# Adding the local attention mask with four quarter-array products behind a two-column product

## The chip, the cores and the metric

The kernel runs on one core of a Trainium2 chip. The metric is the device time of one execution in microseconds. Five engines work beside each other, each with its own stream of instructions: TensorE (PE in the profile; its weight loads are listed apart, as PEld), VectorE (DVE), ScalarE (ACT), GpSimd (POOL) and SyncE (SP), which here starts all transfers. They wait for one another by semaphores.

## The reference, cut to what matters

The input is x, 4 sequences of 1024 tokens of 128 numbers. A feed-forward part of two local-attention layers runs first, then a global attention, then the same feed-forward part again:

```python
x = x + 0.5 * ffn(layernorm(x))        # two local layers
x = x + attention(layernorm(x))        # global, causal, 16 heads of 8
x = x + 0.5 * ffn(layernorm(x))        # two local layers again

# one local layer, 8 heads of 64, windows of 64 tokens
q, k = rotary_xpos(l2norm(q) * qs, l2norm(k) * ksc)
bk, bv = look_around(bk), look_around(bv)       # own window and the one before
sim  = einsum('bhwid,bhwjd->bhwij', bq, bk)
mask = (i < j) | (i > j + WINDOW) | (j == -1)   # a band; the first window has none before it
attn = softmax(where(mask, -max, sim))
o    = einsum('bhwij,bhwjd->bhwid', attn, bv)
x = x + o @ wo
h = layernorm(shift_token(x)); h = (h @ w1 + b1); x = x + (a * gelu(g)) @ w2 + b2
```

A window of 64 queries sees 128 keys. The mask is the same for every head, sequence and window, except that the first window of a sequence has nothing before it.

## The kernel before, in words

A local layer goes through the sequence in 8 tiles of 128 tokens (two windows). For each tile a step (`step`) runs on every engine; a step has four slots, s = 0 to 3, one for each of the 4 sequences. The stages are skewed: in slot s the projections are those of tile n and sequence s, the scores those of the sequence one slot earlier (so in slot 0 of the last sequence of the tile before), the turned probabilities two slots earlier, the weighting of the values three slots earlier; the gated part behind the attention runs one to two steps later. The two first and the last step of a layer are written out, those between run in a hardware loop with the tile number in a register. Two layers run in a row without a break (16 tiles and a run-out of two steps), once before and once after the global attention: 64 slots with scores each time, 128 in all.

On TensorE a slot has this order, set by the code: `project_qk` and `project_v` (L646, L636), `weigh_values` (L707, quarter or half arrays), `turn_qk` (L659: the rotated q and k of a sequence are transposed into PSUM; k's half waits for `rotk_done` from GpSimd), one piece of the gated part (slot 0 `gate(0)` L719, slot 1 `linear(0)` L726, slot 2 `out_mlp` L736, slot 3 `mean` L754), `scores` (L672 and L677), another piece (slot 0 `gate(1)`), `turn_probs` (L691), another piece (slot 2 `out_attention` L746, slot 3 `variance` L761).

`scores` fills a PSUM tile `ps_s` of 128 partitions by two banks of 512: the partitions are the 2 windows (w) by 64 queries, a bank i holds 4 heads by 128 keys. First the mask is written as a product: the identity matrix `identb` as the 128 by 128 weights, the tile's column of `mask` as the moving operand, repeated for the 4 heads, one product of 512 columns for each bank (L672, bf16). The second of these also carries the wait for `qkt_sb`, which ScalarE raises when it has copied `kT` (L1334). Then 32 products add the scores (L677, f32). Each uses a quarter of the array, 64 rows by 64 columns: the rows are the 64 numbers of a head (i picks the upper or lower half of the partitions of `qT` and `kT`), the columns the 64 queries of window w. `last` of them raises `s_ps`.

VectorE then takes the row maxima (`maxima`, L1033), ScalarE the exponentials (L1356), VectorE their sums (L980) and reciprocals, GpSimd the normalised probabilities (L1500), TensorE their transposes (L691), which ScalarE copies out (`keep_probs`, L1344). ScalarE's own order in a slot is squares of q and k (L1313, `sqk`), copies of v and outputs, inverse norms, copies of `qT` and `kT` (L1330, L1334), GELUs in slot 0 (L1364), `keep_probs`, exponentials. Before `gate(0)` TensorE waits for the normalised `hn` from VectorE (L1100).

`band_mask` builds the mask on the host, one column of 128 keys for each of the 8 tiles; it is loaded once at the start (L464), as are the other constants.

Of the kernel before, what the change touches and what calls it, by code (L numbers as in the profile page):

```python
# [8 lines left out]
BF16 = mybir.dt.bfloat16  # L9
# [4 lines left out]
P = 128  # L14
B, S = 4, 1024
NT = S // P
# [3 lines left out]
PAIRS = FH // 2  # L20
WIN = 64
# [36 lines left out]
def need(eng, count, layer, n, c):  # L58

    v = count.at(layer, n, c)  # L60
    if not isinstance(v, int) or v > count.first:
        eng.wait_ge(count.sem, v)


def program(nc, x, wqkv, qkscale, wo, w1, w2, cols, rope_cos, rope_sin, bandmask, identb_d, identf_d,
            gw, g_cos, g_sin, causal, stack_ones, out):
    ctx = ExitStack()
    with ctx:
        def sb(name, shape, dt=F32):
            return ctx.enter_context(nc.sbuf_tensor(name, shape, dt))  # L70
# [10 lines left out]
        identf = sb("identf", [P, P])  # L81
        identb = sb("identb", [P, P], BF16)
        ones = sb("ones", [P, P])
        mask = sb("mask", [P, NT, P], BF16)
        ropec = sb("ropec", [P, NT, 2, FD])
        ropes = sb("ropes", [P, NT, 2, FD])
        eps = sb("eps", [P, 1])
# [37 lines left out]
        ps_qk, ps_s = ps  # L125
# [61 lines left out]
        qkt_sb = one("qkt_sb", 2 * B)  # L187
# [127 lines left out]
        def item(cur, s, lag):  # L315

            return (back(cur, 0), s - lag) if s >= lag else (back(cur, 1), s - lag + B)
# [286 lines left out]
        def _(pe):  # L604
# [26 lines left out]
            def step(cur):  # L631
# [31 lines left out]
                def scores(s):  # L663

                    tile, b = item(cur, s, 1)
                    if tile is None:
                        return
                    need(pe, exp_done, *tile, b)
                    for i in range(2):
                        if i == 1:  # L670
                            need(pe, qkt_sb, *tile, 2 * b + 2)
                        pe.matmul(ps_s[:, i, :], identb[:], mask[:, bass.ds(tile[1], 1), :].broadcast_to([P, PAIRS, P]),  # L672
                                  start=True, stop=False, skip_group_check=True)
                    for j in range(PAIRS):
                        for w in range(2):
                            for i in range(2):
                                last = pe.matmul(ps_s[w * 64:(w + 1) * 64, i, j * P:(j + 1) * P],  # L677
                                                 qT[i * 64:(i + 1) * 64, b, j, w * 64:(w + 1) * 64],
                                                 kT[i * 64:(i + 1) * 64, b, j, w * WIN:w * WIN + P],
                                                 start=False, stop=(j == PAIRS - 1), skip_group_check=True)  # L680
                    last.then_inc(s_ps.sem, 1)
# [81 lines left out]
                for s in range(B):  # L763
                    if tile0 is not None:
                        project_qk(s)
                        project_v(s)
                    weigh_values(s)
                    turn_qk(s)
                    if s == 0:
                        gate(0)  # L770
                    if s == 1:
                        linear(0)
                    if s == 2:
                        out_mlp()
                    if s == 3:
                        mean()
                    scores(s)
                    if s == 0:
                        gate(1)
                    if s == 1:  # L780
                        linear(1)
                    turn_probs(s)
                    if s == 0:
                        gate(2)
                    if s == 1:
                        linear(2)
                    if s == 2:
                        out_attention()
                    if s == 3:
                        variance()  # L790
# [9 lines left out]
            with pe.Fori(0, B) as b:  # L800
# [11 lines left out]
                for u in range(2):  # L812
                    pe.wait_ge(gz_done, 2 * b + u + 1)
                    pe.wait_ge(gv_sb, 2 * b + u + 1)
                    for i in range(4):
                        last = pe.matmul(psr[:, u, i * P:(i + 1) * P], zs[u][:, i * P:(i + 1) * P], gw_s[:, 4, :],
                                         start=True, stop=True)
# [757 lines left out]
def band_mask():  # L1575

    q = np.arange(P)[:, None, None] % WIN
    w = 2 * np.arange(NT)[None, :, None] + np.arange(P)[:, None, None] // WIN
    c = np.arange(P)[None, None, :]
    seen = (c >= q) & (c <= q + WIN) & ((w > 0) | (c >= WIN))  # L1580
    return np.where(seen, 0.0, -1e30).astype(np.float32)
# [37 lines left out]
```

## Time and profile before

| | |
|---|---|
| median of 3 runs | 2439.52 us (2437.33 to 2440.29) |
| the profiled execution | 2437.66 us, span 2435.5 us |
| TensorE busy, products | 2105.3 us (86% of the span), 16800 |
| TensorE weight loads | 1087.2 us (45%), 16800 |
| VectorE busy | 1677.2 us (69%) |
| ScalarE busy | 1471.3 us (60%) |
| GpSimd busy | 986.5 us (41%) |
| granted TensorE clock, mean | 0.947 of 2.4 GHz |

How to read it: products are pipelined and their recorded times overlap, so the busy time of TensorE is not its time at work; the starts of products say more. A line of the timeline gives the start and the length of a run of like instructions, and in brackets how long the engine was idle before it and what ended that. The granted clock is 1.00 (2.4 GHz) or 0.50 (1.2 GHz) at any time; a number between is a mean over a stretch.

### The profile page before, as it was taken

The page shows a single profiled execution, that of the slowest core. Times are in us where ns is not written, and L with a number is a line of the kernel's source. Part 1 is how long each engine was busy: PE and PEld are TensorE (multiplying, and loading weights), DVE is VectorE, ACT ScalarE, POOL GpSimd, SP SyncE. Part 2 cuts the span into 40 slices and gives each one's busy share as a digit, 9 for nine tenths or more (in the row PEclk, how much of TensorE's full clock was granted, in tenths as well). Part 3 has the DMA queues.
Part 4 walks back from the last instruction along what each step waited for, and adds up shares of the span by engine and source line. Part 5 has one row for each costly group of instructions (what it writes and reads, how often), then busy time and mean ns, then how long its engine had stood idle before and what let it go on. Part 6 is the DMA issues. An engine that isn't in the chain of part 4 may idle for free. (4 is left out here: it accounts for less than half of the span.)

```text
span 2435.5 us, 47172 instructions
## 1 busy us (share of the span) xinstructions
PE 2105.3 (86%) x16800; PEld 1087.2 (45%) x16800; DVE 1677.2 (69%) x1943; ACT 1471.3 (60%) x3182; POOL 986.5 (41%) x861
## 2 busy tenths in 40 slices
PE   4799999999999774999999999768999999999986
PEld 2455555555555332333433433224555555555553
DVE  3777777788777465666666666147777778787882
ACT  4567766766776431366656656436766676677663
POOL 0666666666666121000000000007666566566660
PEclk9899999999999886699999999769999999999997
DMA  3011111111111113011001100011111111111111
GB/s 95 20 23 26 22 22 38 31 32 22 22 22 22 35 42 102 21 40 40 29 34 41 37 27 20 1 30 27 23 22 22 22 40 29 32 22 22 22 25 39
DMA packets 55879, 75.48 MB, mean 31 GB/s; under 512 B 8904, under 2 KB 28188, under 8 KB 55744
## 3 DMA queue, kind: packets, MB, share of 16 engines
q1 hardware_dynamic: 55744, 73.68, 11.6%
q8 instruction: 85, 1.39, 0.2%
q14 instruction: 50, 0.41, 0.1%
HBM read 30.79 MB, written 8.39 MB: 16 GB/s over the span
## 5 line engine op out<-in xcount | busy, mean ns | idle before, releaser
L1185 DVE TENSOR_REDUCE nm<-psr 128x1 f32<-128x640 f32 (+6 forms) x352 | 354.0, 1028 | 169.0 <-PE psr L838 167.4
L1500 POOL TENSOR_TENSOR pr<-pr,psum_e 128x512 f32<-128x512 f32 x256 | 261.6, 1043 | 434.7 <-DVE psum_e L983 434.7
L1513 POOL TENSOR_TENSOR t<-qkn,rope_n 128x512 f32<-128x512 f32 x256 | 392.2, 1553 | 82.1 <-DVE qkn L1005 82.1
L1344 ACT ACTIVATE prT<-psr 128x512 f32<-128x512 f32 x256 | 142.8, 596 | 262.9 <-PE psr L691 261.8
L1356 ACT ACTIVATE pr<-ps,nmax 128x128 f32<-128x128 f32 x1024 | 278.6, 390 | 5.2 <-DVE nmax L1033 4.8
L646 PE MATMUL ps<-wqkv_s,hs 128*128 128x512 f32 x512 | 248.0, 608 | 26.1 <-DVE hs L970 9.1
L1519 POOL TENSOR_TENSOR t<-t 128x512 f32<-128x512 f32 x128 | 221.1, 1727 | 92.8 <-DVE t L1015 84.9
L1427 ACT ACTIVATE y_in<-ps 128x512 f32<-128x512 f32 x320 | 182.4, 596 | 123.6 <-PE ps L861 101.4
L1427 ACT ACTIVATE t<-ps 128x512 f32<-128x512 f32 (+2 forms) x304 | 152.7, 529 | 136.5 <-PE ps L861 103.8
L1033 DVE TENSOR_REDUCE nmax<-ps 128x8 f32<-128x1024 f32 x128 | 156.1, 1219 | 94.7 <-PE ps L677 94.7
L1537 POOL COPY gel<-y_att 128x256 f32<-128x256 f32 x16 | 6.4, 402 | 529.8 <-PE ps L874 529.8
L996 DVE TENSOR_REDUCE ss<-sqk 128x16 f32<-128x1024 f32 x128 | 155.3, 1213 | 94.2 <-ACT sqk L1313 94.2
L1015 DVE TENSOR_TENSOR t<-qkn,rope_n 128x1024 f32<-128x1024 f32 x128 | 196.8, 1537 | 0.1
L1313 ACT ACTIVATE sqk<-ps 128x1024 f32<-128x1024 f32 x128 | 132.6, 1036 | 96.0 <-PE ps L646 96.0
L672 PE MATMUL ps<-mask,identb 128*128 (+1 forms) x256 | 94.0, 386 | 82.5 <-ACT kT L1334 80.5
L646 PEld LDWEIGHTS ps<-wqkv_s,hs 128*128 128x128 f32 x512 | 98.0, 194 | 150.6 <-issue 137.5
L980 DVE TENSOR_REDUCE psum_e<-pr 128x8 f32<-128x1024 f32 x128 | 154.4, 1206 | 12.1 <-ACT pr L1356 12.1
L659 PE MATMUL psr<-identf,t 128*128 128x128 f32 x1024 | 150.1, 284 | 12.6 <-POOL t L1519 9.4
L1005 DVE SCALAR_TENSOR_TENSOR qkn<-rn,ps 128x1024 f32<-128x1024 f32 x128 | 156.0, 1219 | 5.7 <-ACT rn L1322 4.6
L707 PEld LDWEIGHTS psr<-prT,vprev 128*64 128x64 f32 x2048 | 107.8, 138 | 111.4 <-issue 111.4
L691 PE MATMUL psr<-identf,pr 128*128 128x128 f32 x1024 | 147.6, 282 | 11.2 <-POOL pr L1500 10.8
L1024 DVE TENSOR_TENSOR t<-t 128x512 f32<-128x512 f32 x128 | 93.0, 726 | 81.4 <-POOL t L1513 80.4
(152 smaller groups left out, 4296.4 us busy)
## 6 DMA issues: line engine op xcount, KB each, us to landing
vprev<-vown SPq DMA_DIRECT2D x260, 128.0 KB, 2.3
prT<-scratch SPq DMA_DIRECT2D x24, 144.0 KB
pr<-scratch SPq DMA_DIRECT2D x72, 48.0 KB
wqkv_s<-wqkv SPq DMA_DIRECT2D x4, 768.0 KB, 4.5
scratch<-qT SPq DMA_DIRECT2D x24, 128.0 KB, 2.3
scratch<-oT SPq DMA_DIRECT2D x24, 128.0 KB, 2.3
qkn<-scratch SPq DMA_DIRECT2D x20, 144.0 KB
vown<-scratch SPq DMA_DIRECT2D x60, 48.0 KB
```

Source lines behind the costliest of these rows:

```text
L646: last = pe.matmul(ps_qk[:, j, :], hs[:, s, :], wqkv_s[:, j * INNER:(j + 1) * INNER], start=True, stop=True)
L980: dve.tensor_reduce(psum_e[:, b % 2, 0, :], pr[:, b % 2, :, :], axis=AX, op=ALU.add).then_inc(esum_done.sem, 1)
L996: dve.tensor_reduce(ss[:], sqk[:].rearrange("p (h d) -> p h d", d=FD), axis=AX, op=ALU.add).then_inc(ss_red.sem, 1)
L1005: dve.scalar_tensor_tensor(out=qkn[:, u, :].rearrange("p (h d) -> p h d", d=FD), in0=rn[:].unsqueeze(2).broadcast_to([P, 2 * FH, FD]), sca ...
L1015: dve.tensor_tensor(t1[:, u, :].rearrange("p (a h d) -> p a h d", a=2, d=FD), qkn[:, u, :].rearrange("p (a h d) -> p a h d", a=2, d=FD), r ...
L1033: dve.tensor_reduce(nmax[:, b % 2, :], ps_s[:].rearrange("p a (u k) -> p (a u) k", k=P), axis=AX, op=ALU.max, negate=True).then_inc(max_do ...
L1185: dve.tensor_reduce(nm[:, g % 2, heads[0]:heads[0] + len(heads), t], where[:, :, 0:(t + 1) * P] if 2 <= t < 4 else flat, axis=AX, op=ALU.m ...
L1356: last = act.activation(pr[:, u, j, :], ps_s[:, j // 4, (j % 4) * P:(j % 4 + 1) * P], ACT.Exp, bias=nmax[:, u, j:j + 1])
L1427: act.activation(pT(kt, heads, lo, hi), exp_slot(("exp", g, k))[:, 0:len(heads) * (hi - lo)].rearrange("p (c n) -> p c n", c=len(heads)), ...
L1500: pool.tensor_tensor(half, half, psum_e[:, b % 2, 1, 4 * h:4 * h + 4].unsqueeze(2).broadcast_to([P, 4, P]), ALU.mult).then_inc(p_norm.sem, 1)
L1513: pool.tensor_tensor(dst, src, tab, ALU.mult).then_inc(t2_done.sem, 1)
L1519: pool.tensor_tensor(t1[:, u, INNER:], t1[:, u, INNER:], t2[:, u, INNER:], ALU.add).then_inc(rotk_done.sem, 1)
```

## The change

The mask is added by four products, one for each quarter of the array (w by i), with a 64 by 64 corner of the identity as weights and 512 columns. Ahead of them stands one product of two columns on the full array, into the first two columns of `ps_s`, which the first quarter product then writes over; it comes after both waits, that for `exp_done` and that for `qkt_sb`. So no mask product runs before `kT` is there. The mask table has two columns in place of eight, one for the first window of a sequence and one for all others; the choice is made when the program is built, and no register holds its address any more.

```diff
-        mask = sb("mask", [P, NT, P], BF16)
+        mask = sb("mask", [P, 2, P], BF16)
...
                     need(pe, exp_done, *tile, b)
-                    for i in range(2):
-                        if i == 1:
-                            need(pe, qkt_sb, *tile, 2 * b + 2)
-                        pe.matmul(ps_s[:, i, :], identb[:], mask[:, bass.ds(tile[1], 1), :].broadcast_to([P, PAIRS, P]),
-                                  start=True, stop=False, skip_group_check=True)
+                    need(pe, qkt_sb, *tile, 2 * b + 2)
+                    pe.matmul(ps_s[:, 0, 0:2], identb[:], identb[:, 0:2], start=True, stop=True, skip_group_check=True)
+                    for w in range(2):
+                        first = 0 if isinstance(tile[1], int) and tile[1] == 0 and w == 0 else 1
+                        for i in range(2):
+                            half = slice(i * 64, (i + 1) * 64)
+                            pe.matmul(ps_s[w * 64:(w + 1) * 64, i, :], identb[half, half],
+                                      mask[half, first:first + 1, :].broadcast_to([64, PAIRS, P]),
+                                      start=True, stop=False, skip_group_check=True)
...
 def band_mask():
     q = np.arange(P)[:, None, None] % WIN
-    w = 2 * np.arange(NT)[None, :, None] + np.arange(P)[:, None, None] // WIN
+    w = np.arange(2)[None, :, None]
```

## Rows read from the trace of the kernel before

**Rows 1.** The page's 40 slices of the span: the granted clock, in tenths.

```profile
PEclk9899999999999886699999999769999999999997
```

**Rows 2.** Groups of TensorE: name, shape, count, busy us, mean ns, idle before.

```profile
L677 PE MATMUL ps<-kT,qT 64*64 64x128 f32 x4096 | 144.5, 280 | 0.0
...
L672 PE MATMUL ps<-mask,identb 128*128 x160 | 58.3, 385 | 51.1 <-ACT kT L1334 49.7
```

**Rows 3.** Waits of the whole span: waiter, releaser, us in total, times, longest.

```profile
ACT prT L1344 <- PE psr L691: 261.8, 130, 3.9
...
PEld ps L672 <- ACT kT L1334: 148.8, 100, 2.1
...
DVE nmax L1033 <- PE ps L677: 94.7, 67, 2.8
```

**Rows 4.** Timeline of one loop step, slot 2 into slot 3: start us, length.

```profile
264.28 0.66 PE L659 MATMUL psr<-identf,t 128*128 128x128 f32 x4 [0.18 <-POOL t L1519]
...
264.77 2.74 PE L736 MATMUL psr<-act_t,w_s 128*128 128x512 f32 x6
...
267.35 0.60 PE L672 MATMUL ps<-mask,identb 128*128 x2
...
267.88 1.10 PE L677 MATMUL ps<-kT,qT 64*64 64x128 f32 x32
...
269.05 1.23 DVE L1033 TENSOR_REDUCE nmax<-ps 128x8 f32<-128x1024 f32 x1 [2.34 <-PE ps L677]
...
275.20 1.02 ACT L1313 ACTIVATE sqk<-ps 128x1024 f32<-128x1024 f32 x1 [2.38 <-PE ps L646]
```

**Rows 5.** Timeline, slot 0 of a loop step, and gate(0) of an unrolled step.

```profile
241.19 1.13 PE L719 MATMUL psr<-hn,w_s 128*128 128x512 f32 x2 [0.47 <-DVE hn L1100]
...
243.88 0.39 PE L672 MATMUL ps<-mask,identb 128*128 x1 [1.35 <-ACT kT L1334]
...
244.20 1.10 PE L677 MATMUL ps<-kT,qT 64*64 64x128 f32 x32
...
246.83 1.09 ACT L1344 ACTIVATE prT<-psr 128x512 f32<-128x512 f32 x2 [1.01 <-PE psr L691]
...
474.38 1.10 PE L719 MATMUL psr<-hn,w_s 128*128 128x512 f32 x2
```

**Rows 6.** Timeline, behind the scores of slot 1 and of slot 3.

```profile
258.34 0.66 PE L691 MATMUL psr<-identf,pr 128*128 128x128 f32 x4 [0.27 <-POOL pr L1500]
...
280.72 0.63 ACT L1371 ACTIVATE hq<-hc 128x512 f32<-128x512 f32 x1 [1.50 <-DVE hc L1087]
281.38 1.09 ACT L1344 ACTIVATE prT<-psr 128x512 f32<-128x512 f32 x2
```

**Rows 7.** Timeline of TensorE, from half-array products to full-array ones.

```profile
263.23 0.29 PE L707 MATMUL psr<-prT,vown 128*64 128x64 f32 x4
263.44 0.66 PE L659 MATMUL psr<-identf,t 128*128 128x128 f32 x4
```

**Rows 8.** Timeline of TensorE: mask products of slot 2, and scores of one slot 0.

```profile
220.49 0.60 PE L672 MATMUL ps<-mask,identb 128*128 x2
...
1786.75 0.60 PE L672 MATMUL ps<-mask,identb 128*128 x2
...
1810.68 1.99 PE L677 MATMUL ps<-kT,qT 64*64 64x128 f32 x32
...
1835.14 0.60 PE L672 MATMUL ps<-mask,identb 128*128 x2
```

**Rows 9.** Stretches: us, busy us of each engine (instructions), granted clock, DMA share, GB/s.

```profile
92.00:787.00 695.00, 636.59 (x5707) 360.93 (x5706) 547.24 (x597) 481.44 (x1126) 453.17 (x393) 1.00 0.12 26
...
1806.70:1810.10 3.40, 1.63 (x6) 0.44 (x4) 3.27 (x5) 1.91 (x5) 1.05 (x3) 1.00 0.36 77
1810.10:1813.50 3.40, 3.36 (x34) 2.19 (x35) 1.78 (x2) 1.97 (x2) 3.40 (x4) 0.50 0.00 0
```

**Rows 10.** Timeline of TensorE, its first products.

```profile
11.17 1.11 PE L615 MATMUL ps<-identf,prT 128*128 128x128 f32 x4 [11.17 <-DVE hs L938]
```

## The prediction

> **What bounds the kernel now.** I read the page first, for where the local layers lie: the two long stretches of the span in which TensorE's granted clock stands at nine tenths or more [rows 1]. The groups of instructions come next: the mask is 256 products of 128 by 512, the scores are 4096 products on quarter arrays [rows 2]. Then the waits, which say that neither TensorE nor VectorE alone is the bound: ACT waits for transposes of TensorE, VectorE's row maxima wait for the scores in 67 of 128 slots, and the mask's weight load waits for `kT` from ACT 100 times [rows 3]. So the limit is a loop through all engines, and what an edit is worth differs by slot. I therefore followed one repeated step of four slots in the timeline; successive steps start 46.86 us apart (220.49 to 267.35) [rows 4, 8].
>
> Slot s=2. The second half of turn_qk waits for POOL; from there TensorE runs without a gap through w2, two mask products, scores, transposes, wo and the next projection, and ACT's `sqk` of s=3 waits 2.38 us for that projection. VectorE's maxima wait 2.34 us for the scores [rows 4]. Here every TensorE time is on the path.
>
> Slot s=0. gate(0) and the first mask product run while ACT is still making `kT`. TensorE then waits 1.35 us, and the second mask product, scores, gate(1) and the transposes follow; ACT waits 1.01 us for these transposes before the GELU and exponentials that set the next slot [rows 5]. On the path is only what follows `kT`.
>
> Slot s=1 waits for `kT` too, but after its scores the second transposes wait 0.27 us for POOL's `pr` [rows 6]. In slot s=3 the transposes' copy on ACT starts as the instruction before it ends (281.35 to 281.38), and VectorE is busy up to its maxima. Scores that come 0.1 us later or earlier are not what ends last in either.
>
> **The change part by part.** *Where TensorE has no wait (s=2).* w2 starts its six products at 264.77, ends 267.51 and its last one streams until 267.35, when the first mask product begins. The scores begin at 267.88 [rows 4]: 0.53 us, made of two streams of 0.215 us (a group of two lasts 0.60 us against 0.385 us for one [rows 2, 4]) and 0.1 us for going over from the full array to quarters. That 0.1 us is the price of such a change in the other place I looked at too: the 128x64 products end their stream about 263.35 and the next full-array load begins at 263.44 [rows 7]. After the change: one two-column product, one change to quarters at 0.1 us, and four quarter products side by side, 0.215 us. No row has a two-column product or a bf16 quarter product. For the first the bounds are 0, and 0.053 us from the 64-column products, which come 0.027 us apart (x4 in 0.29 us, each 0.223 us); I take 0.025, the nearest row [rows 7]. For the quarters the nearest row is the scores: 32 quarter products in 1.10 us, each 0.269, so 0.027 us from start to start where one alone would need four times that. Four abreast is what they do [rows 2, 4]. The lower end for the four masks is 0.215, the upper is one after the other, 0.86; the nearest row says the lower, with up to 0.08 us of stagger. Sum 0.025 + 0.1 + 0.215 = 0.34 against 0.53: -0.19 us (-0.24 if the scores' first weight load now hides behind the quarters, -0.11 with full stagger). That holds in 28 full slots and the last slot of both phases: 30 x -0.19 = -5.7 us.
>
> *Where TensorE waits for `kT`.* The first mask product was free: `kT` hid it. After the wait stood one product and the change of array, 0.32 us (243.88 to 244.20) [rows 5]. Now stand the two columns, the change of array and the quarters: 0.34. That is +0.02 us (-0.03 to +0.10), on the path in 28 slots s=0 and in some ten slots of the first steps of the two phases: 38 x 0.02 = +0.8 us. In s=1 and s=3 it costs nothing: POOL's 0.27 us and ACT's order hide it [rows 6]. Without that cover it would be another 1.3 us.
>
> What waits behind the two-column product is only TensorE's own queue, scores and gate(1), which waited for `kT` already. The wait for `exp_done` moves from the first mask product to it, earlier in time than `kT` in every slot I read.
>
> The Trainium skill, TensorEngine Tiling (Array Packing), Key Properties, says that changing the tiling mode drains the engine. The trace agrees in part: the next mode's load begins 0.32 us after a 0.385 us product starts, ahead of its modelled end [rows 2, 5]. The number of changes of array per slot stays two, so this changes no term above; taken as a whole drain of the two-column product it is a rival below.
>
> *The rest, at nothing.* The mask table shrinks from 8 columns of tiles to 2. Its load is over long before TensorE's first product, which waits until 11.17 us for VectorE's memset [rows 10]. The register operation for the mask's address falls away in 40 slots; its load is fetched ahead behind the stream before it. If it is not, 40 x 0.05 us would be 2 us of gain.
>
> *The clock.* In the loop's steps TensorE is at its emptiest in s=0: it waits for `hn`, runs gate(0) and the first mask product, and waits for `kT` [rows 5]. In three of these steps, all in the second phase, the granted clock then fell to half, 1.2 instead of 2.4 GHz: in the step shown it is 1.00 in the stretch ahead and 0.50 in the stretch behind, and the scores take 1.99 us instead of 1.10 [rows 5, 8, 9]. Such a step is 48.39 us long (1786.75 to 1835.14) instead of 46.86: 1.5 us for each fall [rows 4, 8]. The first phase had none, with a clock of 1.00 throughout [rows 9]. So the stretch sits close to where the clock falls, and the change takes 0.215 us of product out of it, since the first mask product's work now stands behind the `kT` wait. How many more falls follow no row can tell; I count by likeness. Of 20 loop steps 3 fell (0.15 of them). The eight unrolled full steps, which lack the wait for `hn`, and 14 slots of the first steps fell never. If the loop steps fall twice as often (+3), and the other 22 places get the loop steps' old rate (22 x 0.15 = +3.3), there are 6.3 more falls: +9.5 us. Bounds: none, 0; and every one of the remaining 39 places, +58, which nothing suggests.
>
> Sum against the profiled execution (2437.66 us, its span 2435.5 and 2.2 around it): -5.7 + 0.8 + 9.5 = +4.6, so 2442.3; I predict 2442. The median shown is 2439.52, 1.9 above that execution, little more than one fall; from it the sum would be 2444.1.
>
> **The rivals.** *The clock falls no more often than before.* For it: 25 of 28 full steps keep the full clock, and the scores with their short products come right behind. Against: three falls in the one kind of slot from which work is taken. Time: 2437.7 - 4.9 = 2432.8; from the median 2434.6. The Trainium skill, TensorE: Matmul & The Clock Gate, Part 1, has throttling as the default, lifted by activity; the trace agrees with the falls behind the emptiest slots, and by that rule less work there does not help, so it speaks against this rival.
>
> *The quarters don't run four abreast (slower).* The mask products stream 512 columns in bf16, the scores 128 in f32; the scores' rate per product may not carry over. If they go two and two, 0.215 us more stand in each slot behind `kT` or w2. s=2: 30 x (+0.02) = +0.7. The 38 slots on the path: 38 x 0.24 = +9. s=1: still under POOL's 0.27. s=3: the copy on ACT starts later by some 0.14 us, 28 x 0.14 = +4. With the clock's 9.5: 2437.7 + 23 = 2461, without 2451. It decides from 0.07 us of extra time in each of the 68 slots on the path, where it has used up the 4.9 us that the products gain.
>
> *The two-column product is drained whole.* A matmul's fixed part is 0.17 us (0.385 less the 0.215 stream [rows 2, 4]), where I charge 0.1 + 0.025. That is +0.05 us in 68 slots, +3.4: 2446.
>
> **How the numbers follow.** Forecast 0.55, clock unchanged 0.23, quarters not abreast 0.12, whole drain 0.10. What a measurement tells from no change is about 0.2%, 4.9 us: below 2434.6 is faster, above 2444.4 slower. The forecast's own range is 2436 to 2448, by three falls more or fewer. Faster: just over half of the second case (0.13) and a part of the forecast with few falls and the upper gain of 0.24 us in s=2 (0.06), 0.19. Slower: 0.12 + 0.07 of the last two, and a quarter of the forecast (0.14), 0.33. Same: 0.48. The range takes in the unchanged clock at 2433 and the drain, and leaves out most of the quarters in pairs: 2433 to 2451.
>
> **What would show it.** In s=2 the scores should start 0.34 us after w2's last stream, in s=0 0.34 us after the two-column product starts, which itself still starts 0.06 us behind `kT`. The four quarter products should begin within 0.08 us of one another. A loop step with full clock should be 46.7 us. The falls of the granted clock in s=0 should number eight to ten instead of three; with three or fewer the clock's term is wrong. The prediction as a whole is wrong if the quarters' group takes over 0.4 us, or if a step without a fall is not shorter than 46.86 us.

## The result, and the profile after

The changed kernel takes 2451.03 us (median of 20 runs, 2434.91 to 2456.49), the kernel before in the same sessions 2439.93 us (20 runs). The ratio of the two sets of runs is 1.0035, with a 95% interval of 1.002 to 1.0051: slower by about a third of a per cent (the two medians are 0.45% apart). The 20 times lie in two groups, six at 2435 to 2440 and fourteen at 2448 to 2456. The profiled execution is one of the upper group, 2452.29 us with a span of 2450.1 us, 14.6 us more than before.

Wherever the clock is whole, the products did what they were meant to do. The groups of instructions of TensorE after the change (name, shape, count, busy us, mean ns, idle before), beside [rows 2]:

```profile
L681 PE MATMUL ps<-kT,qT 64*64 64x128 f32 x4096 | 148.0, 288 | 0.0
...
L675 PE MATMUL ps<-mask,identb 64*64 64x512 bf16 x512 | 55.8, 426 | 0.0
...
L670 PE MATMUL ps<-identb 128*128 128x2 bf16 x128 | 22.0, 172 | 107.4 <-ACT kT L1338 107.4
```

The timeline of TensorE in a loop step, slot 0 and then slot 2, and slot 2 of the next step (start us, length), beside [rows 4, 5]:

```profile
246.22 1.13 PE L723 MATMUL psr<-hn,w_s 128*128 128x512 f32 x2 [0.47 <-DVE hn L1104]
248.90 0.18 PE L670 MATMUL ps<-identb 128*128 128x2 bf16 x1 [1.56 <-ACT kT L1338]
249.01 0.41 PE L675 MATMUL ps<-mask,identb 64*64 64x512 bf16 x4
249.25 1.04 PE L681 MATMUL ps<-kT,qT 64*64 64x128 f32 x32
250.22 1.13 PE L723 MATMUL psr<-hn,w_s 128*128 128x512 f32 x2
...
269.76 2.74 PE L740 MATMUL psr<-act_t,w_s 128*128 128x512 f32 x6
272.34 0.17 PE L670 MATMUL ps<-identb 128*128 128x2 bf16 x1
272.44 0.41 PE L675 MATMUL ps<-mask,identb 64*64 64x512 bf16 x4
272.68 1.04 PE L681 MATMUL ps<-kT,qT 64*64 64x128 f32 x32
273.65 1.09 PE L695 MATMUL psr<-identf,pr 128*128 128x128 f32 x8
...
318.89 0.17 PE L670 MATMUL ps<-identb 128*128 128x2 bf16 x1
```

Four quarter products last 0.41 us together and each of them 0.40, so they start within 0.01 us of one another: they run side by side. From w2's last stream to the scores it is 0.34 us (272.34 to 272.68) in place of 0.53. A loop step is 46.55 us long (272.34 to 318.89) in place of 46.86.

What was lost shows in other steps. The next view is the timeline again, three successive slots 0 of unrolled steps:

```profile
388.28 0.16 PE L670 MATMUL ps<-identb 128*128 128x2 bf16 x1 [1.64 <-ACT kT L1338]
388.38 0.63 PE L675 MATMUL ps<-mask,identb 64*64 64x512 bf16 x4
388.78 1.93 PE L681 MATMUL ps<-kT,qT 64*64 64x128 f32 x32
...
436.23 0.64 PE L675 MATMUL ps<-mask,identb 64*64 64x512 bf16 x4
436.66 1.92 PE L681 MATMUL ps<-kT,qT 64*64 64x128 f32 x32
...
484.50 1.92 PE L681 MATMUL ps<-kT,qT 64*64 64x128 f32 x32
```

The scores take 1.92 us instead of 1.04, and from one such slot to the next it is 47.9 us (388.78 to 436.66) and 47.8 (436.66 to 484.50). The stretches (us, busy us of each engine with its instructions, granted clock, DMA share, GB/s) show what goes with it; the first is most of the first phase (the two local layers ahead of the global attention), beside [rows 9], then one of those slots, then about the same place in a slot 0 of a loop step that kept its clock:

```profile
92.00:787.00 695.00, 627.92 (x5830) 367.17 (x5831) 542.84 (x590) 476.98 (x1113) 440.00 (x387) 0.98 0.12 25
...
435.90:439.50 3.60, 3.36 (x38) 2.36 (x39) 1.87 (x2) 2.06 (x3) 3.60 (x4) 0.54 0.00 0
...
248.90:252.50 3.60, 3.60 (x49) 2.54 (x50) 3.11 (x3) 2.61 (x4) 3.60 (x4) 1.00 0.00 0
```

The granted clock is at its lower level, 1.2 GHz, behind the `kT` wait of these slots. Ahead of the fall TensorE had run gate(0) and then idled 1.64 us for `kT`. From 92 to 787 us, where the clock had been whole before, it now averages 0.98. The unit for all that follows is a slot whose 32 scores last over 1.2 us, called a fall here. Of the 28 slots 0 in full steps, 3 fell before and 12 after; of all 128 slots, 4 and 17.

### The profile page after: what moved, and what is told of

Read it like the earlier page. It is cut to its first block and busy times, and to the rows that moved or that the text cites. A ratio compares the mean times of both kernels' runs of the same rounds, so it can differ in the third digit from the quotient of the medians.

```text
span 2450.1 us, 47947 instructions
## 1 busy us (share of the span) xinstructions
PE 2098.6 (86%) x17184; PEld 1106.9 (45%) x17184; DVE 1680.0 (69%) x1943; ACT 1470.1 (60%) x3182; POOL 974.4 (40%) x861
## 3 DMA queue, kind: packets, MB, share of 16 engines
q1 hardware_dynamic: 55744, 73.48, 11.5%
## 5 line engine op out<-in xcount | busy, mean ns | idle before, releaser
L1517 POOL TENSOR_TENSOR t<-qkn,rope_n 128x512 f32<-128x512 f32 x256 | 380.9, 1509 | 83.1 <-DVE qkn L1009 83.1
L695 PEld LDWEIGHTS psr<-identf,pr 128*128 128x128 f32 x1024 | 115.5, 145 | 73.9 <-issue 45.5
L681 PE MATMUL ps<-kT,qT 64*64 64x128 f32 x4096 | 148.0, 288 | 0.0
```

The costliest lines, as they stand in the source:

```text
L695: last = pe.transpose(bank("pt", 2 * s + h)[:, i * P:(i + 1) * P], pr[:, b % 2, 4 * h + i, :], identf[:])
L1517: pool.tensor_tensor(dst, src, tab, ALU.mult).then_inc(t2_done.sem, 1)
```

## The experiments

All are timed against the kernel before, beside it in the same session; its medians there were 2439.9 (the changed kernel), 2442.7 (e1 to e4), 2441.5 (e5 to e8) and 2441.5 us (e9 to e11). The steps, the falls and the last column are those of the one profiled execution of each, which need not lie at its median: e5's (2419.8 us) is the fastest of its five runs and e2's (2447.2) the fastest of seven, e7's (2431.2) the slowest of five and e9's (2442.8) the slowest of ten. The last column adds the two phases, each from the start of its first scores to the start of its last; it holds nothing of the global attention between them.

| kernel | median us | ratio (95%) | loop step without a fall | falls in 28 slots 0 | falls in 128 slots | two phases, us |
|---|---|---|---|---|---|---|
| before | 2439.9 | | 46.86 | 3 | 4 | 1453.1 |
| after | 2451.0 | 1.0035 (1.002 to 1.0051) | 46.56 | 12 | 17 | 1464.2 |
| e1 | 2429.2 | 0.9946 (0.993 to 0.9961) | 46.57 | 5 | 7 | 1448.2 |
| e2 | 2458.7 | 1.0067 (1.0051 to 1.0083) | 47.16 | 8 | 12 | 1473.4 |
| e3 | 2430.6 | 0.9952 (0.9936 to 0.9968) | 46.40 | 3 | 5 | 1442.9 |
| e4 | 2434.9 | 0.9964 (0.9952 to 0.9977) | 46.85 | 0 | 2 | 1448.7 |
| e5 | 2425.4 | 0.9943 (0.9927 to 0.9958) | 46.57 | 0 | 2 | 1440.3 |
| e6 | 2439.6 | 1.0001 (0.9986 to 1.0015) | 46.57 | 7 | 9 | 1452.2 |
| e7 | 2427.2 | 0.9944 (0.993 to 0.9958) | 46.39 | 0 | 2 | 1438.7 |
| e8 (after again) | 2453.9 | 1.0037 (1.0017 to 1.0057) | 46.57 | 14 | 18 | 1467.5 |
| e9 | 2432.7 | 0.9972 (0.9953 to 0.9991) | 46.56 | 5 | 7 | 1450.9 |
| e10 | 2451.7 | 1.0026 (1.0005 to 1.0046) | 46.57 | 12 | 16 | 1464.3 |
| e11 (after, third) | 2454.7, one run | | 46.56 | 11 | 15 | 1462.9 |

Three profiles of the same kernel (after, e8, e11) give 12, 14 and 11 falls; the other counts come from one profile each, so a difference of two or three falls between kernels tells nothing by itself. The last column goes with the falls: among the kernels whose step without a fall is 46.56 or 46.57 us, it is 1440.3 us with 2 falls (e5) and 1464.2 with 17, and 1.6 to 2.1 us for each further fall in every one of them.

**e1: the stretch ahead of `kT` filled again.**

```diff
                     need(pe, exp_done, *tile, b)
+                    if s != 2:
+                        pe.matmul(ps_s[:, 0, :], identb[:], mask[:, 1:2, :].broadcast_to([P, PAIRS, P]), start=True, stop=True, skip_group_check=True)
                     need(pe, qkt_sb, *tile, 2 * b + 2)
```

> The changed kernel with one more full-array product of 512 columns ahead of the kT wait in slots 0, 1 and 3 (into ps_s, where the first quarter product writes over it), so that TensorE's stretch before kT is as full as in the kernel before. Theory A (the time is lost because the stretch in slot 0 became emptier and the granted clock falls there more often): falls in slot 0 back to about 3 to 5 from 16, loop steps without a fall at 46.56 us as in the changed kernel, time near 2440 - 9 = 2431 us, ratio 0.996. Theory B (the falls come from the quarter products or the two-column product themselves, which would count for less): falls stay at 10 or more, time 2448 to 2452. Theory C (no clock: the new products cost on the path): the filler adds or is hidden, time at or above the changed kernel's 2451.

2429.24 us, with 5 falls in slots 0. The timeline of TensorE in slot 0, with the added product at 244.99:

```profile
244.03 1.13 PE L725 MATMUL psr<-hn,w_s 128*128 128x512 f32 x2 [0.46 <-DVE hn L1106]
244.99 0.38 PE L670 MATMUL ps<-mask,identb 128*128 128x512 bf16 x1
246.72 0.18 PE L672 MATMUL ps<-identb 128*128 128x2 bf16 x1 [1.35 <-ACT kT L1340]
246.82 0.41 PE L677 MATMUL ps<-mask,identb 64*64 64x512 bf16 x4
247.07 1.04 PE L683 MATMUL ps<-kT,qT 64*64 64x128 f32 x32
```

The wait is 1.35 us again, as in [rows 5], and everything behind it lies as in the changed kernel (two columns to scores 0.35 us). With a product whose result nobody reads the kernel takes some 22 us less than the changed one. In the profiled runs 16.0 us of it lie in the two phases (1448.2 for 1464.2), which is 10 falls at 1.6 us. Theories B and C fall: the quarter and two-column products are all still there.

**e2: the emptier stretch without quarter products.** The kernel before, both mask products behind the wait:

```diff
+                    need(pe, qkt_sb, *tile, 2 * b + 2)
                     for i in range(2):
-                        if i == 1:
-                            need(pe, qkt_sb, *tile, 2 * b + 2)
```

> The kernel before with both full-array mask products behind the kT wait, no quarter products at all. On the path this adds 0.215 us in some 38 slots, 8 us. Theory A: the stretch in slot 0 is as empty as in the changed kernel, falls rise to 9 to 16, time 2440 + 8 + 9 to 19 = 2457 to 2467. Theory B: falls stay at about 3, time 2448.

2458.72 us, within what theory A gave, and 8 falls where 9 or more had been expected, in a profiled run 11.5 us under the median. Two slots 0, one step apart:

```profile
249.68 0.60 PE L671 MATMUL ps<-mask,identb 128*128 x2 [1.65 <-ACT kT L1333]
250.21 1.10 PE L676 MATMUL ps<-kT,qT 64*64 64x128 f32 x32
...
296.82 1.02 PE L671 MATMUL ps<-mask,identb 128*128 x2 [1.65 <-ACT kT L1333]
297.77 1.99 PE L676 MATMUL ps<-kT,qT 64*64 64x128 f32 x32
```

Full-array products behind the wait raise the falls too, and a step without a fall is 0.30 us longer besides.

**e3: the quarters ahead of the wait.** In slots 0, 1 and 3 the wait moves behind them, with two columns of zeros added on the full array to carry it:

```diff
                     need(pe, exp_done, *tile, b)
-                    need(pe, qkt_sb, *tile, 2 * b + 2)
+                    if s == 2:
+                        need(pe, qkt_sb, *tile, 2 * b + 2)
...
+                    if s != 2:
+                        need(pe, qkt_sb, *tile, 2 * b + 2)
+                        pe.matmul(ps_s[:, 0, 0:2], identb[:], mask[:, 1, 63:65], start=False, stop=False, skip_group_check=True)
```

> The changed kernel with the four quarter products ahead of the kT wait in slots 0, 1 and 3; a full-array product that adds two columns of zeros carries the wait behind them (slot 2 as in the changed kernel). From the kT wait to the scores 0.1 us should stand in place of 0.35, which gains 0.24 us in some 38 slots on the path, 9 us. Theory A: the quarter products (0.24 us) fill the stretch again, falls at 3 to 6, time 2440 - 9 - 9 = 2422 to 2426. Theory B: quarter products count for little, falls stay at 10 or more, time 2433 to 2440.

2430.62 us, over 4 us above the range of theory A, with 3 falls as it said. Slot 0:

```profile
246.66 0.17 PE L671 MATMUL ps<-identb 128*128 128x2 bf16 x1
246.76 0.41 PE L676 MATMUL ps<-mask,identb 64*64 64x512 bf16 x4
248.39 0.18 PE L681 MATMUL ps<-mask,identb 128*128 128x2 bf16 x1 [1.22 <-ACT kT L1342]
248.50 1.10 PE L685 MATMUL ps<-kT,qT 64*64 64x128 f32 x32
249.53 1.12 PE L727 MATMUL psr<-hn,w_s 128*128 128x512 f32 x2
```

Quarter products fill the stretch as the full ones do. From the wait's end to gate(1) it is 1.14 us (248.39 to 249.53) against 1.32, a gain of 0.18 where I expected 0.24. The scores do start 0.11 us behind the wait, but their block lasts 1.03 us up to gate(1) (248.50 to 249.53) where the changed kernel's lasts 0.97 (249.25 to 250.22): their first weight load starts with them (248.50), behind a change of array, where in the changed kernel it starts 0.21 us ahead of them (249.04). In its profiled run the global attention, which no kernel here changes, also took 6 us longer than in e1's: from the last scores of the first phase to the first of the second 846.2 us against 840.1. In all the profiled runs this part lies between 833.5 (e2) and 849.3 us (e7), so single times of kernels a few us apart don't rank them. The granted clock differs there as well: from 830 to 1630 us it averages 0.91 in e2 and e5 (836.2 us), 0.90 in e1 and 0.89 in e7.

**e4: the kernel before with its first mask product twice.**

```diff
-                    for i in range(2):
+                    for i in (0, 1) if s == 2 else (0, 0, 1):
```

> The kernel before with its first mask product issued twice in slots 0, 1 and 3, ahead of the kT wait. Theory A: the stretch in slot 0 is fuller than in the kernel before, its falls (3 in the profiled run) go to 0 or 1, loop steps stay at 46.87, time 2440 - 3 to 5 = 2435 to 2437. Theory B or C: no change, 2440, falls about 3.

2434.92 us, no fall left in the slots 0, steps unchanged. The two phases are 4.4 us shorter than before (1448.7 for 1453.1): the kernel before had paid for its three falls as well.

**e5 and e6: twice and half the product of e1.** e5 has two products of 512 columns in slots 0 and 1, e6 one of 256 columns in slots 0, 1 and 3. The first edit is e5's, the second e6's.

```diff
+                    if s < 2:
+                        for _ in range(2):
+                            pe.matmul(ps_s[:, 0, :], identb[:], mask[:, 1:2, :].broadcast_to([P, PAIRS, P]), start=True, stop=True, skip_group_check=True)
```

```diff
+                    if s != 2:
+                        pe.matmul(ps_s[:, 0, 0:256], identb[:], mask[:, 1:2, :].broadcast_to([P, 2, P]), start=True, stop=True, skip_group_check=True)
```

> The changed kernel with two full-array products of 512 columns ahead of the kT wait in slots 0 and 1. Theory A (an emptier stretch in slot 0 lets the clock fall more often): no falls left in slot 0 of the full steps, a few only in the first steps, full steps without a fall 46.56 us, time 2429 - 3 falls of 1.4 = 2424 to 2427. Rival (any product there does it, its length doesn't matter): as with one product, 7 falls, 2429.

> The changed kernel with one product of 256 columns, half as long, ahead of the kT wait in slots 0, 1 and 3. Theory A: falls between those with the whole product (7) and with none (19), 9 to 13, time 2432 to 2440. Rival (any product there does it): 7 falls, 2429.

2425.43 us with no fall in the slots 0, and 2439.55 us with 7. From no product over half, one and two the falls are 12, 7, 5, 0, the times 2451, 2440, 2429, 2425 and the two phases 1464.2, 1452.2, 1448.2, 1440.3 us: it is not any product that does it, its length counts. A longer product also leaves less of the wait (1.56, 1.45, 1.35, 1.13 us); whether the added work or the shorter idle time keeps the clock up was not separated. The stretch of e5 and its two phases in the granted clock:

```profile
242.37 1.12 PE L726 MATMUL psr<-hn,w_s 128*128 128x512 f32 x2 [0.46 <-DVE hn L1107]
243.33 0.59 PE L671 MATMUL ps<-mask,identb 128*128 128x512 bf16 x2
245.06 0.18 PE L673 MATMUL ps<-identb 128*128 128x2 bf16 x1 [1.13 <-ACT kT L1341]
```

```profile
92.00:787.00 695.00, 639.55 (x5961) 369.87 (x5961) 551.94 (x601) 482.93 (x1129) 454.62 (x394) 1.00 0.12 26
1665.00:2360.00 695.00, 638.83 (x5995) 370.07 (x5996) 550.74 (x601) 482.06 (x1121) 451.68 (x390) 1.00 0.12 26
```

**e7: the quarters ahead, and e5's products ahead of them in slots 0 and 1.**

```diff
                     need(pe, exp_done, *tile, b)
+                    if s < 2:
+                        for _ in range(2):
+                            pe.matmul(ps_s[:, 0, :], identb[:], mask[:, 1:2, :].broadcast_to([P, PAIRS, P]), start=True, stop=True, skip_group_check=True)
```

The rest of the edit is that of e3.

> The quarter products ahead of the kT wait in slots 0, 1 and 3 as in e3, and two full-array products of 512 columns ahead of them in slots 0 and 1. Theory A: no falls in the full steps, full loop steps at 46.40 us as in e3, time 2430.6 - 5 = 2423 to 2427, below both kernels. Rival: the added products delay the scores behind kT, steps 46.5 us or more, 2430 or more.

2427.22 us, steps of 46.39 us and no falls in the slots 0. Its full steps are the shortest of all, and its two phases, 1438.7 us, are 1.6 us below e5's. That its time isn't below that of e5 may lie in the global attention, 849.3 us in its profiled run against e5's 836.2, but these are its slowest run and e5's fastest. e5 and e7 both beat the kernel before, by 0.57 and 0.56%; which of the two is faster is not settled.

**e9 and e10: where the product has to stand.** e9 has e1's product in slot 0 alone (`if s == 0`), e10 in slots 1 and 3 alone (`if s in (1, 3)`).

> The changed kernel with one product of 512 columns ahead of the kT wait in slot 0 alone. Theory A, with slot 0 as the place: the full steps fall as seldom as with the product in slots 0, 1 and 3 (about 5 of 28), time 2429 to 2434; a few falls more in the first steps, whose other slots are empty too. Rival (the work per step counts, wherever it stands): falls 12 or more, 2440 to 2447.

> The same product in slots 1 and 3 alone, none in slot 0. Theory A with slot 0 as the place: the full steps fall as often as in the changed kernel (12 or more of 28), time 2444 to 2452, with a few falls less in the first steps. Rival (the work per step counts): falls about 7, time 2430 to 2436.

e9 has 5 falls in the slots 0 and 2432.66 us, e10 12 and 2451.7. Both hold the same product, e10 even twice in each step; only in slot 0 does it help. e9's profiled run took 2442.79 us with those 5 falls, and its global attention 847.4.

**e8 and e11: the changed kernel again.**

> The changed kernel unaltered, for a second profile. Its 20 runs lie in two groups, 2435 to 2440 and 2448 to 2456. If theory A holds for these as well, a run of the lower group has at most 10 falls in the local layers and one of the upper group 14 or more, with equal steps where the clock did not fall (46.56). If instead the groups differ by something else, the falls will be alike and the steps not.

> The changed kernel unaltered, a third profile, to catch a run of its lower group of times (2435 to 2443). Theory A: if the run lies in that group, its falls are at most 10 and its steps without a fall 46.56 us; in the upper group 19 or 20 falls as in the two profiles so far.

Both profiled runs fell into the upper group, 2455.19 and 2454.7 us, with 14 and 11 falls in the slots 0, 18 and 15 in all, and steps of 46.57 and 46.56 us. Counted by the stretches at the lower clock between the first and the last scores of each phase, in place of slow scores, the first two profiles have 19 and 20, the numbers of the last expectation, and e11 has 17. No run of the lower group was profiled. Whether it has fewer falls was not shown: the global attention alone, with its 16 us between the shortest and the longest, could make the gap as well.

## Why the prediction came out as it did

The mechanism was foreseen: faster products, and a clock that falls more often because the stretch ahead of `kT` became emptier. Its sizes were not. The products gave back more than forecast, in the `kT` slots with the other sign, and the clock took twice as much. The sum, 2442, is 9 us short, and the measured time lies outside the forecast's own 2436 to 2448; the range reached up to 2451 to take in rivals that did not come true, so that the time falls on its edge is luck. A time above 2444.4, which it called slower, had a chance of 0.33 there.

*Slot 2.* Forecast -0.19 us. The scores start 0.34 us behind w2, as worked out, but the block of scores is also shorter: 0.97 us to the transposes (272.68 to 273.65) against 1.03 (267.88 to 268.91), which the timeline of the kernel before shows:

```profile
267.88 1.10 PE L677 MATMUL ps<-kT,qT 64*64 64x128 f32 x32
268.91 1.09 PE L691 MATMUL psr<-identf,pr 128*128 128x128 f32 x8
```

In all -0.25 us, the end that I had kept for a first weight load hidden behind the quarters.

*Slots that wait for `kT`.* Forecast +0.02. From wait to gate(1) it is 1.32 us (248.90 to 250.22); before, the same from 243.88 lasted to 245.23, 1.35: -0.03, the lower bound again and a gain in place of a loss. A loop step gains 0.31 us, nearly all of these two; an unrolled one 0.22 us (46.23, from 2318.47 to 2364.70, against 46.45, from 407.56 to 454.01). That is 20 x 0.31 + 8 x 0.22 = 8 us in the full steps, where I had 4.9.

*The clock.* The step of the prediction that failed in size. I had three falls becoming six in the loop steps, 1.2 in the unrolled ones and 2.1 in the first steps, 6.3 more falls at +9.5 us. Counted were 9 loop steps, 3 unrolled ones and 5 slots of the first steps: 17 against 4, 13 more. The count before was misread too. The prediction says that the first phase had no fall and that the first steps never fell, but its window of [rows 9] opens at 92 us, and ahead of it, in a slot of the first steps, one fell (timeline of the kernel before):

```profile
88.54 1.67 PE L677 MATMUL ps<-kT,qT 64*64 64x128 f32 x32
```

The price held nearly: 47.8 to 48.3 us for a step with a fall against 46.23 to 46.56, 1.4 to 1.7 us where I had 1.5. Thirteen more at 1.5 are 19.5 us; less the 8 us that the products gave back, 11.5. The trace has 11.1 in the two phases, from their first scores to their last (724.7 and 728.4 us before, 732.3 and 731.9 after):

```profile
79.47 1.10 PE L677 MATMUL ps<-kT,qT 64*64 64x128 f32 x32
...
804.21 1.10 PE L677 MATMUL ps<-kT,qT 64*64 64x128 f32 x32
...
1646.71 1.10 PE L677 MATMUL ps<-kT,qT 64*64 64x128 f32 x32
...
2375.10 1.10 PE L677 MATMUL ps<-kT,qT 64*64 64x128 f32 x32
```

```profile
80.95 1.04 PE L681 MATMUL ps<-kT,qT 64*64 64x128 f32 x32
...
813.28 1.04 PE L681 MATMUL ps<-kT,qT 64*64 64x128 f32 x32
...
1656.51 1.04 PE L681 MATMUL ps<-kT,qT 64*64 64x128 f32 x32
...
2388.40 1.17 PE L681 MATMUL ps<-kT,qT 64*64 64x128 f32 x32
```

The rest of the 14.6 lies outside: 1.5 us ahead of the first scores, 0.7 in the global attention, 1.3 at the end; what made it was not traced. The likeness that I counted by, that places which had never fallen would take the loop steps' old rate, missed that the loop steps' own rate would go to nearly half.

*The rivals.* Clock unchanged: wrong, 17 falls for 4, and e1, e4, e9 and e10 show that it is the work ahead of `kT` in slot 0. Quarters one pair at a time: wrong, four start within 0.01 us of one another. The whole drain of the two-column product: wrong, the quarters begin 0.11 us behind it, less than its 0.18 us. One recorded sign of being wrong came true by its letter: the quarters' group takes 0.41 us, over the 0.4 named there. That limit was set too low, since one product alone lasts 0.40 us; what it was to catch, quarters one after the other, did not happen.

## What to carry to other kernels

Work that is hidden behind a wait cost nothing here (steps unchanged in e1 and e4) and was still worth something: a product that TensorE ran while it waited kept the clock up, and moving it behind the wait lost more than the faster products gained. Before TensorE work is taken out of a stretch that already waits, look at the granted clock stretch by stretch, and count how often it falls now. The test is cheap: put a product whose result is overwritten into the wait, and see whether the time goes down.

## What the runs showed that was not expected

The falls of the changed kernel come in runs. In the unrolled steps and the loop step behind them the scores slowed at 388.8, 436.7, 484.5 and 532.6 us, 47.8 to 48.1 us, one such step, apart; the second profile of that kernel has the same four from 388 us on, the third the first three of them, and e10 all four. In the kernel before and in e2 no two successive full steps fell. What holds a run together was not tried.
